# Attention scores of a 128-query tile: one maximum and one subtraction over all 16 heads, in place of two of each over 8 heads

**Profile.** One profiled execution on the slowest core, in us unless ns is written; L12 is line 12 of the kernel. 1 busy time (PEld: TensorE's weight loads), 2 busy tenths in 40 slices (PEclk: granted clock), 3 DMA queues, 4 the chain that ended last, 5 costly groups with the idle time before them and its releaser, 6 DMA issues.

```text
span 152.6 us, 3147 instructions
## 1 busy us (share of the span) xinstructions
PE 140.1 (92%) x1082; PEld 109.3 (72%) x1082; DVE 115.9 (76%) x231; ACT 97.0 (64%) x175; POOL 79.4 (52%) x117
## 2 busy tenths in 40 slices
PE   6688789788998999999999999999999999999981
PEld 2256567667777768788787888888888888888861
DVE  1578987999999478399996868677687577678592
ACT  3254535144233596499978778877877977877900
POOL 3349990268331352502259132985986985984030
PEclk9999999999999999999999999999999999999999
DMA  3850003000500000000000599970040000000004
GB/s 103 270 191 0 0 0 121 25 2 4 140 0 4 6 0 0 0 4 0 0 0 0 118 366 389 376 272 5 0 137 4 0 0 0 0 0 0 0 2 136
DMA packets 9316, 10.21 MB, mean 67 GB/s; under 512 B 536, under 2 KB 7256, under 8 KB 9304
## 3 DMA queue, kind: packets, MB, share of 16 engines
q1 hardware_dynamic: 9016, 9.68, 19.3%
q10 hardware_dynamic: 288, 0.37, 0.8%
HBM read 9.49 MB, written 0.56 MB: 66 GB/s over the span
## 4 chain that ended last, share of the span: by engine, by line
PE 63%; DVE 17%; issue 5%; POOL 3%; ACT 2%; DVEq 0%; POOLq 0%; ACTq 0%
PE bank L912 10%; PE bank L911 10%; PE bank L910 10%; PE score L910 10%; PE score L912 9%; PE score L911 9%; DVE mx L652 6%; DVE shifted L665 4%; DVE rec L670 3%; ACT probs L530 1%; PE bank L982 1%; PE bank L998 1%; POOL xn L358 1%; DVE stats L689 1%; DVE result L880 1%
## 5 line engine op out<-in xcount | busy, mean ns | idle before, releaser
L706 DVE TENSOR_TENSOR h_lo<-score,h_hi 128x512 fp32r<-128x512 f32 x64 | 43.7, 687 | 13.4 <-ACT h_hi L551 12.8
L544 ACT ACTIVATE score<-score,b_pair 128x512 f32<-128x512 f32 x64 | 42.3, 661 | 12.5 <-PE score L912 9.3
L551 ACT ACTIVATE h_hi<-score 128x512 fp32r<-128x512 f32 x52 | 31.2, 600 | 2.4
L530 ACT ACTIVATE probs<-bank 128x512 f32<-128x512 f32 x24 | 13.5, 596 | 23.9 <-PE bank L982 23.9
L910 PE MATMUL score<-x_hi,w_lo 128*128 128x512 f32 x64 | 26.0, 406 | 0.0
L911 PE MATMUL bank<-h_lo,w_hi 128*128 128x512 f32 x64 | 25.4, 396 | 0.0
L912 PE MATMUL bank<-h_hi,w_hi 128*128 128x512 f32 x64 | 25.4, 396 | 0.0
L910 PE MATMUL bank<-h_hi,w_lo 128*128 128x512 f32 x64 | 25.3, 395 | 0.0
L912 PE MATMUL score<-x_hi,w_hi 128*128 128x512 f32 x64 | 25.2, 394 | 0.0
L911 PE MATMUL score<-x_lo,w_hi 128*128 128x512 f32 x64 | 25.2, 393 | 0.0
L422 POOL TENSOR_TENSOR y_sum<-y_sum,y_gated 128x512 f32<-128x512 f32 x11 | 14.3, 1298 | 20.3 <-DVE y_gated L832 19.0
(11 more groups left out here) (134 smaller groups left out, 210.7 us busy)
## 6 DMA issues: line engine op xcount, KB each, us to landing
w_raw<-in_w SPq DMA_DIRECT2D x16, 256.0 KB, 4.7
gate_all<-gate_rows SPq DMA_DIRECT2D x8, 512.0 KB, 8.6
X<-in_x SPq DMA_DIRECT2D x2, 256.0 KB, 4.4
out<-result SPq DMA_DIRECT2D x1, 256.0 KB, 2.2
out<-result SPq DMA_DIRECT2D x2, 128.0 KB, 1.8
pa<-in_par_a ACTq DMA_DIRECT2D x1, 206.5 KB, 3.7
pb<-in_par_b ACTq DMA_DIRECT2D x1, 152.0 KB, 4.4
cst<-in_const SPq DMA_DIRECT2D x1, 140.0 KB, 4.1
```

Of the source, the lines that this page charges most:

```text
L530: nc.scalar.activation(probs[:, t % 2, j * QUAD * P:(j + 1) * QUAD * P], turned_bank[u % 2][:], ACT.Exp, scale=SCALE).then_inc(exp_done, 1)
L544: nc.scalar.activation(score[:, r, :], score[:, r, :], ACT.Gelu, bias=b1_pair[:, u * HCH + c:u * HCH + c + 1]).then_inc(gelu_done, 1)
L551: nc.scalar.activation(h_hi[:, r, :], score[:, r, :], ACT.Copy).then_inc(h_hi_done, 1)
L706: nc.vector.tensor_tensor(h_lo[:, r, :], score[:, r, :], h_hi[:, r, :].bitcast(f32), ALU.subtract).then_inc(h_done, 1)
```

**Timings so far.**

| | before |
|---|---|
| time, median of 3 runs | 155.05 us (154.77 to 155.67) |
| span of the profiled execution, first to last instruction | 152.6 us |
| TensorE matmul busy | 140.1 us (92%) |
| VectorE busy | 115.9 us (76%) |
| ScalarE busy | 97.0 us (64%) |
| GpSimd busy | 79.4 us (52%) |
| granted TensorE clock, mean | 0.998 |

**Task.**

```python
def attention(x, y):                     # x: layer-normalised tokens, y: context
    q, k, v = linear(x, Wq, bq), linear(y, Wk, bk), linear(y, Wv, bv)   # split into 16 heads of 8
    score = einsum('bhqd,bhkd->bhqk', q, k) / sqrt(8)
    weights = softmax(score, axis=-1)    # over 77 keys: subtract the maximum, exp, divide by the sum
    return linear(einsum('bhqk,bhkd->bhqd', weights, v), Wo, bo)

x = x + attention(layernorm(x), ctx)
x = x + moe(layernorm(x))                # 8 experts 128 -> 512 -> 128, gelu, two per token, with a capacity
```

**Change tried.** The two calls of `maximum` and of `shift` for a tile become one each, over four banks instead of two (16 heads, 1232 columns in 4 x 4 x 77). On VectorE the residual of tile k-3 now stands between the maximum and the subtraction. On TensorE all twelve matmuls of a tile's scores wait for the one subtraction of the tile before, and the order is by part (three parts, four banks each) instead of by half; the turns wait for the whole subtraction.

```diff
--- before.py
+++ after.py
@@ -647,22 +647,21 @@
             def pair_view(ap3):
                 return ap3.rearrange("p g (h k) -> p g h k", k=KEYS)
 
-            def maximum(t, a):
-                dve.wait_ge(scored, 2 * t + a + 1)
+            def maximum(t):
+                dve.wait_ge(scored, t + 1)
                 nc.vector.tensor_reduce(
-                    mx[:, t % 2, 2 * a * GH:2 * (a + 1) * GH].rearrange("p (g h) -> p g h", g=2),
-                    pair_view(score[:, 2 * a:2 * a + 2, 0:GCOLS]), AX.X, ALU.max).then_inc(max_done, 1)
-
-            def shift(t, a):
-                dve.wait_ge(max_done, 2 * t + a + 1)
-                if t >= 2 and a == 0:
+                    mx[:, t % 2, :].rearrange("p (g h) -> p g h", g=GROUPS),
+                    pair_view(score[:, :, 0:GCOLS]), AX.X, ALU.max).then_inc(max_done, 1)
+
+            def shift(t):
+                dve.wait_ge(max_done, t + 1)
+                if t >= 2:
                     dve.wait_ge(turned, QUADS * (t - 1))
 
-                s = pair_view(score[:, 2 * a:2 * a + 2, 0:GCOLS])
-                o = pair_view(shifted[:, t % 2, 2 * a * GWIDTH:2 * (a + 1) * GWIDTH]
-                              .rearrange("p (g w) -> p g w", w=GWIDTH)[:, :, 0:GCOLS])
-                m = mx[:, t % 2, 2 * a * GH:2 * (a + 1) * GH].rearrange("p (g h) -> p g h", g=2)
-                nc.vector.tensor_tensor(o, s, bc(m.unsqueeze(3), [P, 2, GH, KEYS]), ALU.subtract)\
+                o = pair_view(shifted[:, t % 2, :].rearrange("p (g w) -> p g w", w=GWIDTH)[:, :, 0:GCOLS])
+                m = mx[:, t % 2, :].rearrange("p (g h) -> p g h", g=GROUPS)
+                nc.vector.tensor_tensor(o, pair_view(score[:, :, 0:GCOLS]),
+                                        bc(m.unsqueeze(3), [P, GROUPS, GH, KEYS]), ALU.subtract)\
                     .then_inc(shift_done, 1)
 
             def reciprocal(t):
@@ -715,15 +714,13 @@
                 for j in DRAIN_LOW.get((k, MIDDLE), []):
                     low(j % RING, h_hi_done, j + 1)
                 if k < TILES:
-                    maximum(k, 0)
-                    shift(k, 0)
+                    maximum(k)
                 if 0 <= k - 3 < TILES:
                     residual(k - 3)
                 if k < TILES:
-                    maximum(k, 1)
                     if k == 0:
                         low_q(1)
-                    shift(k, 1)
+                    shift(k)
                 if 0 <= k - 3 < TILES:
                     stats_of(k - 3)
                 if 0 <= k - 4 < TILES:
@@ -961,21 +958,20 @@
 
             def scores(t):
                 b, tt = t // BATCH_TILES, slice(t * P, (t + 1) * P)
-                for a in range(2):
-                    if t >= 1:
-                        pe.wait_ge(shift_done, 2 * (t - 1) + a + 1)
-                    for n, (w, m) in enumerate(((q_lo, kb_hi), (q_hi, kb_lo), (q_hi, kb_hi))):
-                        for g in (2 * a, 2 * a + 1):
-                            rows = slice(32 * g, 32 * (g + 1))
-                            last = mm(score[:, g, 0:GCOLS], w[rows, tt], m[rows, b, :],
-                                      start=(n == 0), stop=(n == 2))
-                    last.then_inc(scored, 1)
+                if t >= 1:
+                    pe.wait_ge(shift_done, t)
+                for n, (w, m) in enumerate(((q_lo, kb_hi), (q_hi, kb_lo), (q_hi, kb_hi))):
+                    for g in range(GROUPS):
+                        rows = slice(32 * g, 32 * (g + 1))
+                        last = mm(score[:, g, 0:GCOLS], w[rows, tt], m[rows, b, :],
+                                  start=(n == 0), stop=(n == 2))
+                last.then_inc(scored, 1)
 
             def turns(t, quads):
                 for j in quads:
                     c0, c1 = j * QUAD, (j + 1) * QUAD
                     u = QUADS * t + j
-                    pe.wait_ge(shift_done, 2 * t + (1 if c1 * P <= 2 * GWIDTH else 2))
+                    pe.wait_ge(shift_done, t + 1)
                     if u >= 2:
                         pe.wait_ge(exp_done, u - 1)
                     for c in range(c0, c1):
@@ -1069,7 +1065,7 @@
             def steps_of_experts(at):
 
                 if at == (TILES, FIRST):
-                    pe.wait_ge(shift_done, 2 * TILES)
+                    pe.wait_ge(shift_done, TILES)
                 for j in DRAIN_UP.get(at, []):
                     step_up_0(j)
                 for j in DRAIN_DOWN.get(at, []):
```

**Forecast.** VectorE was taken to bound the loop from the third tile on: 0.2 to 0.3 us less in each of five tiles, 1.1 to 1.6 us, nothing net from tiles one and two, gave 153.7 us, within 152.9 to 154.8.

**Outcome.** The edit saved 1.2% of the run time.

The kernel with the change takes 153.31 us (median of 4, 152.84 to 153.51) against 154.91 us before, a ratio of 0.9883 with a 95% interval of 0.9848 to 0.9918. It is faster by 1.6 us, 1.2%. Timed once more, beside the kernel that only reorders, it took 152.66 us against 155.3 us, a ratio of 0.9807 (0.9754 to 0.9861).

The account below looks back on a forecast made before the run.

Parts of the forecast that it names:

- VectorE sets the pace from the third tile on: Attention loop, third tile to the end: VectorE sets the pace; two maximum-subtraction pairs cost about 3.08 us of each tile.
- A saving of 0.2 to 0.3 us in a tile: Steady tiles: merged pair takes 2.86 us, or 2.76 with waiting hidden, instead of 3.08; 1.1 to 1.6 us over five tiles.
- The third tile eats the gain of the first two: Third tile: all twelve score matmuls stand behind the subtraction, costing 0.3 to 0.4 us, which cancels tiles one and two's gain.
- the scores were hidden: Steady tiles, TensorE: the next tile's scores have over a microsecond before they are wanted, so gathering them costs nothing.
- Slower, if the projection becomes the gate: Later scores push TensorE's projection back 0.5 us in each of five tiles; gain gone, about 156.3 us; chance of slower 0.07.
- An earlier start is carried to the end: Behind the loop: TensorE is nearly full, and an earlier start there is carried to the end.

**Why the prediction was right.**

The forecast was 153.7 us, from 152.9 to 154.8, and faster with a chance of 0.70; measured were 153.31 us against 154.91, a ratio of 0.9883 (0.9848 to 0.9918). The mechanism was right, and part of the closeness is luck. The forecast put 1.1 to 1.6 us on the five tiles that VectorE paces and nothing on what comes ahead of them. The trace lost 1.92 us in the five and 0.18 us ahead, so both terms were too small. The device time lost only 1.6 us; timed once more it lost 2.6 us, and the 152.66 us of that timing lie below the range. Why the two timings differ stays open.

**The main cause.** In five of the eight tiles VectorE paces the attention loop (busy 24.03 of 24.58 us before the change, 22.45 of 22.66 after), and the change shortens its work in each of them by 0.38 us, from a period of 4.92 to 4.54 us. About two thirds of that is waiting: before, each of two subtractions stood right behind the maximum that it needs, and started about 0.12 us later than an instruction that doesn't need that maximum. The change merges the two pairs into one, so that one wait is left, and puts the residual into that one. One third is the two instructions fewer, each worth 0.065 us. With the order changed and nothing merged (two maxima, the residual, then two subtractions) both waits went: the period was 4.67 us and the kernel took 153.28 us. Merging with nothing put between wasn't tried; an estimate from the 0.13 us that the merged pair waits where no residual stands in it is 4.67 us too. TensorE's side had no part in it: with all twelve score matmuls of a tile behind one wait, and VectorE as before, the kernel took 154.97 us, ratio 1.0031 (0.9988 to 1.0074); with one maximum and one subtraction on VectorE and the scores half by half, 153.08 us and again a period of 4.54 us.

**VectorE sets the pace from the third tile on: right from the fourth on.** In the third, VectorE still waited 1.41 us for ScalarE's q before the change:

```profile
23.81 0.75 DVE L618 SCALAR_TENSOR_TENSOR q_lo<-bank,pa,q_hi 128x512 fp32r<-128x512 f32 x1 [1.41 <-ACT q_hi L494]
```

From there on it had hardly any idle time for five tiles. The maxima and subtractions, each counted from its start to the next instruction's, took 3.08 us of a tile before and 2.69 us after. This 0.39 us is, to 0.01 us, what the period lost, and the five periods, 24.58 us before, are 22.66 us after.

**A saving of 0.2 to 0.3 us in a tile: right in kind, too small.** The forecast took the pairs from 3.08 to 2.76 us, 0.32 us less, and two terms of the sum were mis-sized. A column was put at 1.08 ns, from two widths of different instructions (687 ns for 512 columns, 799 ns for 616); the 1232 columns of a tile's maximum in one, two and four instructions (1.34, 1.41 and 1.54 us) give 1.04 ns (1.34 us less 0.065, by 1232), which is 0.05 us for the two times 616 columns. And the wait of a subtraction for its maximum was put at 0.1 us; it is 0.12 (0.82 us from start to start against 0.705). 0.32 + 0.05 + 0.02 us is the 0.39 that was measured.

The Trainium skill (Vector Engine (DVE) Microarchitecture Reference, Measured stream behaviour on trn2) gives 1.0417 ns a column and about 75 ns for each instruction. The 1.04 ns of this kernel agree; its 65 ns are a little less.

**The third tile eats the gain of the first two: wrong.** The forecast added 0.3 to 0.4 us there, since twelve score matmuls instead of what was left of them now stand behind the subtraction. The twelve took 0.70 us, against 0.69 for the six before. Gathering the scores cost 0.10 us ahead of the paced tiles (from the first low part of q to the first reciprocal 14.92 instead of 14.82 us, with that part alone), and the whole change gained 0.18 us there. This and the saving in the five tiles make the 2.11 us that the trace lost from the first low part of q to the last addition to the result. In the steady tiles the scores were hidden, as forecast: VectorE had no idle time before the maximum that reads them.

**Slower, if the projection becomes the gate: not met, but near.** The rival was that the residual, now wanted sooner, would wait for TensorE's projection. It didn't wait: VectorE had no idle time before it in the steady tiles. Nor was the projection pushed back by the 0.5 us that this rival needs: it starts 2.03 us after the reciprocal of its tile, and started 2.04 us after it before. In the timeline of the changed kernel it ends 0.09 us ahead of the residual at 35.75 us, where before it ended 0.28 us ahead (36.72 and 37.00):

```profile
35.27 0.39 PE L1001 MATMUL bank<-pb,attnT 128*128 128x128 f32 x2
```

In the other steady tiles it ends 0.03 to 0.13 us ahead. How much more VectorE could save here before the projection sets the pace wasn't tried.

**An earlier start is carried to the end: right.** From the sixth reciprocal, where the paced tiles end, to the turn of the sum near the end of the program both kernels take 97.53 us.

**What to carry to other kernels.**

On the engine that paces a loop, look at what stands right behind what. An instruction that needs the result of the one just ahead of it pays a wait that the idle column hardly shows (the page before has 0.5 us of idle time ahead of all sixteen subtractions, where 0.12 us each would be 1.9). An independent instruction between the two takes the wait away without any merging; here that alone brought 0.25 of the 0.38 us. Merging small instructions saves the start-up of each one that goes (0.065 us here) and, where the instructions come in dependent pairs, the wait in each pair that goes. Count both, and try the order first: it needs no rebuilding of another engine's waits.

**What the runs showed of the hardware that was not expected.**

Twelve score matmuls of 32 rows, on four groups of 32 rows, take no longer than six on two: 0.70 us from 18.62 us on after the change, 0.69 us for the six that were left of them before, and 0.71 us when the twelve are issued half by half behind one wait. So starting half of them sooner was worth only about 0.1 us ahead of the paced tiles. The Trainium skill (TensorEngine Tiling (Array Packing), Key Properties) says that different tiles of the array can load weights and multiply in parallel; these durations agree.

The cost of a dependent pair on VectorE was larger than the start-up of an instruction, 0.12 us against 0.065. The Trainium skill (VectorE: DVE Perf Modes, The DRAIN you can't avoid) tells of eight copies that took the same time with and without a semaphore after each, and that the semaphore costs nothing extra there; it doesn't say that one copy needed the result of another. Here a subtraction that waits for the instruction ahead of it starts 0.82 us after a maximum of 616 columns, 0.03 us after the maximum's end in the timeline, and an instruction that doesn't need that maximum 0.705 us after it, before its end. For such a pair the measurement decides: the wait has a price. Whether the 0.12 us are the semaphore or the way of the result to where it can be read, these runs don't tell apart.
